# A tile of the last norm handed from VectorE to GpSimd, and the last store cut in four

### What does this kernel compute?

```python
x = layernorm(x + attention(x, adj, adj, Wq, Wk, Wv, Wo))
# second layer
top1 = argmax(x.mean(axis=1) @ router_w + router_b)
support = einsum('bnh,bhk->bnk', x, expert_w[top1])
o = einsum('bnm,bmk->bnk', adj, support)
mean, var = ...                      # per expert, over all its graphs
y = relu((o - mean) * rsqrt(var + 1e-5) * bn_gamma[top1] + bn_beta[top1])
return layernorm(x + y)              # this line and the one above: the last phase
```

### What does the change do?

The tuple of tiles whose norm POOL makes has 2 beside 3; DVE is left with tiles 0 and 1. The counts that others wait for follow from the tuple. The store of the last graph is issued tile by tile, each as soon as its tile is done.

```diff
-        POOL_ROWS = (3,)
+        POOL_ROWS = (2, 3)
...
             for n, i in enumerate(OUT_ORDER):
-                sp.wait_ge(dve_out, (NT - len(POOL_ROWS)) * (n + 1))
-                sp.wait_ge(pool_out, len(POOL_ROWS) * (n + 1))
-                sp.dma_start(out[i].rearrange("(t p) n -> p t n", p=P), z_home[i]).then_inc(f_store, 16)
+                own = NT - len(POOL_ROWS)
+                for t in range(NT if n == B - 1 else 0):
+                    sp.wait_ge(*((dve_out, own * n + t + 1) if t < own else (pool_out, len(POOL_ROWS) * n + t - own + 1)))
+                    sp.dma_start(out[i, t * P:(t + 1) * P, :], z_home[i][:, t, :]).then_inc(f_store, 16)
+                if n < B - 1:
+                    sp.wait_ge(dve_out, own * (n + 1))
+                    sp.wait_ge(pool_out, len(POOL_ROWS) * (n + 1))
+                    sp.dma_start(out[i].rearrange("(t p) n -> p t n", p=P), z_home[i]).then_inc(f_store, 16)
...
-            sp.wait_ge(f_store, 16 * B)
+            sp.wait_ge(f_store, 16 * (B - 1 + NT))
```

### Where does the old version spend its time?

The page is one execution under the profiler, slowest core; times in us unless marked ns, Lnnn a source line. Parts: engine busy times, 40 slices in busy tenths (PEclk is TensorE's granted clock), DMA queues, the critical chain, the costliest instruction groups (busy, mean ns, idle before and its releaser), DMA issues.

```text
span 2347.0 us, 48550 instructions
## 1 busy us (share of the span) xinstructions
PE 2190.3 (93%) x14496; PEld 1694.6 (72%) x14496; DVE 1682.8 (72%) x4296; ACT 1642.0 (70%) x3876; POOL 1750.1 (75%) x3196
## 2 busy tenths in 40 slices
PE   5789999999999999999999999999999999998864
PEld 3557777777777777777777777777777777776654
DVE  4576868677686867767685867768686776758468
ACT  2676777676776767677676767677676767767357
POOL 3688878787787878778787878778787877878124
PEclk8889999999999999999999999999999999999886
DMA  5897574756657484765657475665758466564887
GB/s 179 268 295 216 152 247 135 242 164 190 194 163 224 142 259 138 204 190 184 194 160 242 137 243 159 192 195 160 226 142 263 134 200 192 185 188 144 323 285 288
DMA packets 213140, 471.60 MB, mean 201 GB/s; under 512 B 41040, under 2 KB 49232, under 8 KB 206096
## 3 DMA queue, kind: packets, MB, share of 16 engines
q1 hardware_dynamic: 212112, 467.45, 64.6%
q10 hardware_dynamic: 768, 1.05, 0.2%
HBM read 269.11 MB, written 65.01 MB: 142 GB/s over the span
## 4 chain that ended last, share of the span: by engine, by line
PE 49%; POOL 30%; issue 9%; DVE 6%; SPq 3%; DMA 1%; ACT 1%; ACTq 0%; POOLq 0%; DVEq 0%
POOL fold L796 13%; PE t_bank L397 10%; POOL fold L798 9%; PE p_bank L297 9%; PE p_bank L296 9%; PE p_bank L295 9%; POOL fold L803 7%; PE o_bank L418 6%; PE s_bank L375 5%; SPq L827 2%; DVE att L599 1%; PE o_bank L409 1%; DMA qk_w<-qk_split 1%; SPq L833 0%; DVE pt L608 0%
## 5 line engine op out<-in xcount | busy, mean ns | idle before, releaser
L796 POOL TENSOR_TENSOR fold<-att 128x256 f32<-128x256 f32 x1024 | 756.7, 739 | 316.7 <-DVE nmax L599 209.7
L599 DVE CUSTOM_DVE_ANT_0 att<-s_bank,adj_t 128x512 f32<-128x512 f32 x1024 | 695.4, 683 | 356.0 <-PE s_bank L375 355.1
L492 ACT ACTIVATE att<-att,nmax 128x512 f32<-128x512 f32 x1024 | 738.2, 721 | 175.9 <-POOL fold L796 161.6
L559 ACT ACTIVATE pt<-t_bank 128x512 f32<-128x512 f32 x832 | 488.6, 595 | 325.9 <-PE o_bank L418 215.9
L397 PEld LDWEIGHTS t_bank<-ident,att 128*128 128x128 f32 x4096 | 500.5, 141 | 198.8 <-issue 73.0
L397 PE MATMUL t_bank<-ident,att 128*128 128x128 f32 x4096 | 627.3, 276 | 17.2 <-ACT pt L559 12.9
L798 POOL TENSOR_TENSOR fold<-fold 128x128 f32<-128x128 f32 x1024 | 508.3, 496 | 80.3
L375 PE MATMUL s_bank<-k_stack,q_stack 128*128 128x512 f32 x1024 | 496.0, 485 | 29.0 <-DVE nmax L599 19.6
L803 POOL TENSOR_TENSOR fold<-fold 128x64 f32<-128x64 f32 x1024 | 361.7, 353 | 80.2
L418 PE MATMUL o_bank<-pt,v 128*32 128x256 f32 x4096 | 248.5, 383 | 10.1 <-ACT pt L559 7.6
L375 PEld LDWEIGHTS s_bank<-k_stack,q_stack 128*128 128x128 f32 x1024 | 196.6, 192 | 54.9 <-DVE nmax L599 39.0
(11 more groups left out here) (371 smaller groups left out, 3643.6 us busy)
## 6 DMA issues: line engine op xcount, KB each, us to landing
q_stack<-qk_t SPq DMA_DIRECT2D x1024, 64.0 KB, 3.6
k_stack<-qk_t SPq DMA_DIRECT2D x1008, 64.0 KB, 2.0
qk_w<-qk_split SPq DMA_DIRECT2D x121, 512.0 KB, 5.0
slot_a<-expert_split SPq DMA_DIRECT2D x16, 2048.0 KB, 8.0
slot_b<-vo_split SPq DMA_DIRECT2D x15, 2048.0 KB, 7.8
slot_a<-vo_split SPq DMA_DIRECT2D x15, 2048.0 KB, 10.1
stage<-in_xT SPq DMA_DIRECT2D x16, 1024.0 KB, 5.6
adj_t<-in_adj SPq DMA_DIRECT2D x64, 256.0 KB, 8.2
```

Source lines behind the costliest of these rows:

```text
L492: eng.activation(att[:, u % 4, j, :], att[:, u % 4, j, :], ACT.Exp, bias=nmax[:, u % 4, j:j + 1], scale=-1.0, accum_out=rsum[:, u % 4, j:j ...
L559: eng.activation(pt[:, j, :, (u % 2) * P:(u % 2 + 1) * P], t_bank[r % 2][:, :].rearrange("p (m n) -> p m n", m=NT), ACT.Copy).then_inc(act ...
L599: eng.tensor_tensor_reduce(out=att[:, u % 4, j, :], in0=s_bank[r % 2][:, :], in1=adj_t[:, t, :], scale=-2.0, scalar=3.0e38, op0=ALU.add, o ...
L796: eng.tensor_tensor(fold1[:, :], a[:, 0:256], a[:, 256:512], ALU.add).then_inc(pool_fold1, 1)
```

### How fast was the old version?

| what | value |
|---|---|
| median of three runs | 2346.52 us |
| the profiled execution's own time | 2348.8 us |
| its span in the trace | 2347.0 us |
| busy in 2300:2310 of the trace: DVE, ACT, POOL, PE | 9.86, 9.19, 5.67, 4.82 us |
| DMA share in 2300:2310 and in 2320:2330 | 1.05 and 0.56 |
| idle time of ACT ahead of a graph's squares, waiting for DVE's mean | 0.4 us in eight graphs, 1.79 and 1.33 us in the last two |

### Faster or slower?

New time over old: 0.9968, so close to no change.

With the change the kernel takes 2340.55 us (median of 8 runs, 2338.23 to 2341.72), against 2346.99 us (8 runs, 2344.95 to 2350.45). The ratio of the means is 0.9968, with a 95% interval from 0.9958 to 0.9978: a gain of 0.3%, 5.2 to 9.9 us. Single executions of one kernel differ by up to 5.5 us, so the parts of the gain are read from the traces, over the stretch that the change touches: from POOL's first affine tile of the last phase to the end of the span. It is 89.8 us before (from 2257.18 to 2347.0) and 82.6 us after (from 2254.69 to 2337.3), 7.2 us less. The 2.5 us by which the phase starts sooner in the profile after lie ahead of all that was changed; in the six traces of this document it starts anywhere from 2254.69 to 2258.23 us, whatever was changed.

The account below looks back on a forecast made before the run. DVE was taken to bound the last phase at 5.05 us per graph, then ACT at 4.67 us. Gains of 3.6 and 2.2 us, 0.4 us for stores, less some 0.3 us, in all 5.9 us: 2340.6 us, between 2339.0 and 2342.6.

Parts of the forecast that it names:

- That DVE had no slack and took 5.05 us for each graph, and that the bound goes over to ACT: Last phase: DVE never idles in its 5.05 us per graph; losing a tile, it needs about 4.3 us and ACT sets the pace.
- The transposes were to start later and still come in time: Last phase, POOL's longer turn: transposes of the graph two turns ahead start about 1 us later, with as much slack left.
- The size of ACT's turn: Last phase: ACT needs 4.67 us per graph, then waits 0.38 us for DVE's mean; 4.67 us becomes the pace.
- the 3.6 us of the prediction's sum: Middle turns: ACT's wait of 0.38 us goes in eight graphs, and about 0.6 us of smaller waits, 3.6 us.
- The last two graphs: At the end ACT's 1.79 us wait goes and about 0.9 us of its 1.33 us wait stays, gaining 2.2 us.
- DVE's third tile: Norm in the last phase: the tile taken from DVE saves about 0.75 us, leaving its turn about 4.3 us.
- The rival, that POOL and DVE slow each other on the norm until POOL sets the pace: Last phase norm: 1.3 us per tile, POOL's turn 5.2 us, total 2348.6 us; chances within 0.2% 0.23, slower 0.05.
- The end: After the last deviation: two POOL tiles end some 0.3 us later than three on DVE; four stores count only 0.4 us.
- The reason for the caution: Last stores: the store of the graph before is still under way, so the four stores count only 0.4 us.

### Why the prediction held, and which of its terms were mis-sized

**The main cause.** Before, DVE set the pace of the last phase from the fifth graph on, 5.05 us for each graph, and ACT waited for it; with a tile of the norm handed to POOL, DVE needs 4.15 us, ACT sets the pace with 4.56 us, and the last phase takes 82.6 us instead of 89.8 us. With the tile moved and the store left as it was, the last phase took 83.5 us (ratio of the whole time 0.9976, interval 0.9966 to 0.9985); with the four stores and three tiles on DVE it took 89.1 us (ratio 0.9997, interval 0.9988 to 1.0007). So the tile gives 6.3 us and the stores 0.8 to 0.9 us.

**That DVE had no slack and took 5.05 us for each graph, and that the bound goes over to ACT.** DVE's own turn was 5.05 us without idle time from its first norm on, but the phase went at that pace only from the fifth graph on. ACT's first squares of the first five graphs, in the timeline before:

```profile
2263.22 0.72 ACT L1177 ACTIVATE x<-adj_t,weight 128x512 f32<-128x512 f32 x1 [1.77 <-DVE weight L1264]
...
2267.80 0.70 ACT L1177 ACTIVATE qk_w<-qk_t,weight 128x512 f32<-128x512 f32 x1
...
2272.36 0.71 ACT L1177 ACTIVATE k_stack<-k_stack,weight 128x512 f32<-128x512 f32 x1
...
2276.93 0.71 ACT L1177 ACTIVATE slot_b<-slot_b,weight 128x512 f32<-128x512 f32 x1
...
2281.80 0.72 ACT L1177 ACTIVATE att<-att,weight 128x512 f32<-128x512 f32 x1 [0.22 <-DVE weight L1264]
```

The first three turns take 4.58, 4.56 and 4.57 us without a wait: ACT set the pace there already. DVE makes the sums of the first two graphs with no norm between them, and so its mean starts 2.1, 0.9 and 0.4 us ahead of ACT's squares of the second, third and fourth graph; its longer turn used that lead up. The gain of the middle turns was added up from ACT's waits, so this cost the forecast nothing.

The second half held. Two runs show it: with a third tile on POOL as well, DVE idles 0.65 us more in each turn and the turn stays 4.56 us; with ACT's squares cut to half the columns the turn falls to 4.15 us and the phase to 76.9 us. ACT's waits after the change, over the whole phase (engine, tile and line, the releaser: us in total, times, longest us):

```profile
ACT x L1174 <- DVE spread L1250: 2.4, 1, 2.4
ACT x L1182 <- DVE weight L1269: 2.0, 1, 2.0
ACT att L1182 <- DVE weight L1269: 1.2, 1, 1.2
```

The first two lie ahead of the first graph's squares, the third ahead of the last graph's. Between them ACT waits for nobody. The transposes were to start later and still come in time, and they did: after the sums of the first graph DVE waits for nothing but ACT's root.

**The size of ACT's turn.** This term missed. It was taken as the old turn less the wait of ACT that the trace shows, 5.05 - 0.38 = 4.67 us, and is 4.56 us, as the first three turns before already showed. An operation of ACT that follows another at once starts about 0.1 us ahead of the other's end (the affine step from 2318.91 runs 1.50 us, and the next square starts at 2320.32); one that has to wait loses this as well. The Trainium skill, "ScalarE: Activation LUTs", section "What ACT_TABLE_LOAD costs", states that back-to-back ACTIVATEs overlap by about 93 ns, and by that the trace agrees. So a wait shown as 0.38 us cost 0.49 us a turn. Nine such waits and one of 0.22 us, the 3.6 us of the prediction's sum, cost 4.7 us, and as the first graph's squares came 0.25 us later, the turns in the middle gave 4.4 us, counted from the start of the phase.

**The last two graphs.** Of the waits of 1.79 us and 1.33 us that ACT had there, the prediction let the first go and 0.9 us of the second stay, a further 2.2 us. The first went and 1.15 us of the second stayed; the gain between the squares of the third graph from the end and those of the last is 6.53 - 4.43 = 2.1 us. This step held.

**DVE's third tile.** It was priced at 0.75 us, a DVE turn of 4.3 us. It is 0.90 us (2.29 us for three tiles, 1.39 us for two) and the turn 4.15 us, as the run with half the squares shows. This cost the forecast nothing, since ACT's turn is longer than either.

**The rival, that POOL and DVE slow each other on the norm until POOL sets the pace.** They do slow each other, but the change takes part of that away. The timeline before, one operation a line:

```profile
2327.32 0.55 DVE L1274 TENSOR_SCALAR sup<-sup,weight 128x512 f32<-128x512 f32 x1
...
2327.39 1.04 POOL L1137 TENSOR_SCALAR sup<-sup,weight 128x512 f32<-128x512 f32 x1 [2.19 <-DVE weight L1270]
...
2327.78 0.92 DVE L1274 TENSOR_SCALAR sup<-sup,weight 128x512 f32<-128x512 f32 x1
...
2328.41 0.93 POOL L1129 TENSOR_SCALAR att<-att,spread 128x512 f32<-128x512 f32 x1
...
2328.63 0.99 DVE L1274 TENSOR_SCALAR sup<-sup,weight 128x512 f32<-128x512 f32 x1
```

DVE's first tile takes 0.55 us. Its second and third, begun while a tile of POOL is under way, end 0.27 us and 0.28 us behind the end of that tile (2328.70 behind 2328.43, 2329.62 behind 2329.34): the two engines take turns. The Trainium skill, "SBUF — State Buffer", section "Who interferes with whom", states that a tensor_scalar of VectorE can enter a 2-port mode, and that in such a mode it contends with GpSimd for a shared pair of ports, which the first to issue holds while the other blocks. The trace agrees with that in the turn-taking; whether the tiles ran in such a mode, and which port it is, no row shows. With two tiles on DVE, its last one is done before POOL's affine step begins, and an affine tile of POOL takes 0.76 us instead of 0.93 us. POOL's turn is therefore 1.96 + 1.52 = 3.5 us and not the 3.9 us of the prediction, far from the 5.2 us that the rival put it at, which would have been over the old pace. The residual, whose first operand lies in PSUM, takes 0.68 us an operation in either kernel, beside POOL's work too.

**The end.** Two tiles on POOL end 0.2 us later behind the last root than three on DVE did; the prediction took 0.3 us. This term missed: the four stores were given 0.4 us and gave 0.9 us: the end comes 3.9 us behind the last tile of the norm, and 4.8 us with one transfer. The reason for the caution, that the data of the store before were still moving, was right, but it was priced too high. DMA's busy tenths after, from 2320 to 2338 us, each digit 0.45 us:

```profile
DMA  9000099999910008999992006999999999995000
```

The last two graphs are one block of 5.5 us, without a break from about 2330.8 to 2336.6 us; the two stores before them are blocks apart. In all four traces with four stores the end comes 7.3 us behind the issue of the last but one graph's store (after the change 2337.3 behind 2330.03), with one transfer 8.2 us in both. With half the squares the last tile was done 2.5 us behind that issue instead of 3.4 us, and yet the end was again 7.3 us behind it, and 4.8 us behind the tile. So with four stores it is the last but one graph, and no longer the last tile, that the end hangs on; that cutting the last transfer finer would give nothing more follows from the unbroken block and was not tried.

In sum: the terms put the gain at 5.9 us, and the two traces show 7.2 us in the last phase, 0.8 us of the difference in the middle turns and 0.5 us in the stores. In the whole time, whose medians differ by 6.4 us, this is smaller than the spread of single runs. The forecast of 2340.6 us also took its 5.9 us off 2346.52 us, the median of the first three runs, where that of eight is 2346.99 us. That it lies within 0.1 us of the measured median is luck; what held is the step from DVE's pace to ACT's, and the size of the gain to within 1.3 us.

### What carries over to other kernels?

An engine with no idle time hands on only what the next one has in slack: weigh a move by the second-longest turn (here 5.05 us against 4.56 us), not by the work that is moved (0.90 us). Read that second turn where its engine does not wait, as in the first three turns here, and not as the long turn less a wait. Look at the last turns by themselves, where an engine has less to do and longer waits, since 2.1 us of the 6.5 us came from there. Where two engines take turns on one kind of operation, a move can pay on both: here DVE lost a tile that cost it 0.90 us, though the first in line takes 0.55 us, and POOL's affine tiles, freed of a neighbour, fell from 0.93 to 0.76 us.

### What did the runs show of the hardware that was not expected?

- The fp32 tensor_scalar of 128x512 takes POOL 0.76 us with no DVE tile beside it, and 0.93 or 1.04 us with one; DVE 0.55 us first in line, and 0.92 or 0.99 us behind POOL. With one tile on DVE and three on POOL, POOL's three took 2.54 us.
- A wait of ACT that the trace shows as 0.38 us cost 0.49 us, as ACT's operations overlap by about 0.1 us only when they follow one another at once.
- In the stretch from POOL's first affine tile to the end TensorE's mean granted clock was 0.67 of full speed before and 0.81 after, a mean of stretches at 0.5 and at 1.0, with the same 256 transposes, and its busy time 46.4 and 39.9 us. That the change raised it is not shown: with the tile moved and one store, whose turns are those of the kernel after, it was 0.70, and with three tiles on POOL 0.77. TensorE was not the bound: in either kernel DVE waited for it only ahead of the first graph's sums, some 3 us. What set the clock was not tried.
